# A selective-scan kernel: in every second unit, h times C goes through PE and ACT in place of DVE

## Chip, cores and metric

The kernel runs on one core of a Trainium2 chip. The metric is device time in microseconds (us) of one execution. The core has five engines with a queue each, which run their instructions in order and wait on semaphores: PE (matrix products into PSUM), ACT (activations), DVE (vector operations), POOL (elementwise operations, SBUF only) and SP (here only DMAs).

## The reference

A Mamba block, a layer norm and a routed mixture of experts on 4 x 256 tokens of width 256; only the Mamba block's scan is touched. With 512 inner channels and 16 states, cut to what matters:

```
dt = softplus(x_ssm[..., -1:] * dt_w[:, 0] + dt_b)
A = -exp(A_log)
def step(h, (dt_t, B_t, C_t, u_t)):
    dA = exp(dt_t[..., None] * A)
    h = dA * h + (dt_t * u_t)[..., None] * B_t[:, None, :]
    y_t = sum(h * C_t[:, None, :], axis=-1) + D_param * u_t
y = y * silu(z);  out = y @ out_proj_w.T + residual
```

B and C are the same for all channels and differ by token and state.

## The kernel before, in words

The scan works on tiles of 128 channels (partitions) by 1024 tokens (4 sequences of 256, in columns). There are 4 quarters q of 128 channels and 16 states, so 64 units u = 16 q + k. What one unit passes through:

- ACT, `decay`: exp(dt * A) of the unit into one of two pairs of PSUM banks, `pair(0)` and `pair(1)` (4 KB per partition each). It waits until the scan two units earlier is done.
- POOL, `dbu_unit`: dt * u * B into one of four buffers of `dbu`; it waits until the scan four units earlier is done.
- DVE, `scan`: the recurrence over the tokens (`tensor_tensor_scan`) from the decay and dbu into one of four buffers `hs`.
- PE, `c_bcast`: the state's row of C, broadcast to all partitions by a product with a selector, into the banks `pair(2)`; it waits until the product before has read them (`s_hc`).
- DVE, `times_c`: h times that row, in place. DVE's order is scan u, then product u - 1.
- PE, `y_add`: the product is added to y in the banks `pair(3)` by a product with the identity. PE's order is broadcast u, then y_add u - 1. `y_skip` adds D * u in four pieces a quarter.
- DVE, `gate_y`: after the quarter's last y_add, y times silu(z) leaves the banks; it comes behind scan 1 and product 0 of the next quarter.

Beside this the next quarter's dt is made in small steps. ACT does five activations of `softplus` between the decays of units 1 to 3 of a quarter. POOL corrects the low bits and adds (`low_bits`, two operations, `corrected`, `make_dt`) just before its dbu of units 5, 7 and 9, and makes dt * u (`make_dtu`) at the quarter's end. All orders are written out by hand, partly as loops of the engines (`Fori`) over groups of four units.

Ahead of the scan PE ends the input projection, runs `keep_warm` (five float32 products of 512 columns with the identity) and thereby raises `s_warm`; DVE then zeroes the first columns of the decay banks (a memset, `s_zero`), makes the first dbu itself and begins scan 0. Meanwhile ACT computes silu(z) for the last two channel quarters, from banks 6 and 7 and then another pair. A second `keep_warm` runs ahead of the first y_add. The last unit's product is done in two halves, followed by the output projection; the load of the experts' weights waits for scan 62.

Of the kernel before, what the change touches and what calls it, by code (L numbers as in the profile page):

```python
# [104 lines left out]

def build(nc, x, w_in, params, w_out, e_bias, w_shared, w_exp, ident_d, sel_row_d, sel_c_d, sums_d, iotas_d, out):
    with ExitStack() as ctx:
# [343 lines left out]
        def _(pe):  # L451
# [91 lines left out]
            for q in range(NQ):  # L543
                for k in range(4):
                    u = NS * q + k
                    c_bcast(k, (s_hc, u) if u else (s_c3, 1))
                    if u == 0:
                        keep_warm(WARM_SCAN, 7, xc[:, 0, 0:HALF], HALF)
                    if k == 1 and q:
                        pe.wait_ge(s_yz, q)  # L550
                    if u:
                        y_add((k - 1) % 4, (s_hc, u), first=(k == 1), last=(k == 0))
                    if u == 1:
                        pe.wait_ge(s_dd, 1)
                    if k == 3:
                        y_skip(q, 0)
                with pe.Fori(1, 4) as j:
                    for k in range(4):
                        c_bcast(4 * j + k, (s_hc, 4 * j + (NS * q + k)))
                        y_add((k - 1) % 4, (s_hc, 4 * j + (NS * q + k)))  # L560
                        if k == 2:
                            y_skip(q, j)
# [257 lines left out]
        def _(act):  # L820
# [98 lines left out]
            for q in range(NQ):  # L919
                act.wait_ge(s_dt, q + 1)  # L920
                for k in range(4):
                    u = NS * q + k
                    decay(q, k, k % 2, (s_scan, u - 1) if u >= 2 else (s_zero, 1))
                    if k and q + 1 < NQ:
                        softplus(q + 1, ((), (0,), (1, 2), (3, 4))[k])
                with act.Fori(1, 4) as j:
                    for k in range(4):
# [809 lines left out]
```

## Time and profile before

| | |
|---|---|
| time, median of 3 runs (lowest to highest) | 624.23 us (622.73 to 629.76) |
| the profiled execution: its time | 622.1 us |
| its span, first to last instruction | 620.3 us |
| busy in the span | PE 524.1, DVE 488.1, POOL 382.9, ACT 302.4 us |
| mean granted TensorE clock | 0.979 of full speed |

The scan fills the stretch from 54.57 to about 270 us of the span. The rest, some 350 us, is the norms, the routing and the experts, and the change doesn't touch it. Busy shares are means over stages with different limits; the rows below are from the scan, except where a form of instruction is found elsewhere only. In a timeline a row gives start and duration in us, engine and line, operation, output<-inputs, count; an "idle before" in brackets names what ended it.

### The profile page before, as it was taken

The numbers are of one execution on the slowest core, as the hardware profiler recorded it, in microseconds if no ns is written. First come the engines' busy times: TensorE is split into PE (matmuls) and PEld (weight loads), VectorE is DVE, ScalarE is ACT, GpSimd is POOL, SyncE is SP. The second block draws the span as 40 slices with busy tenths as digits, with TensorE's granted clock in tenths as the row PEclk, the third lists the DMA queues.
The fourth block names the chain that finished last, engine by engine and source line by source line (L and its number), as shares of the span: only waits on it lengthen the run. The fifth ranks groups of instructions, "written<-read, shape, count | busy, mean of one in ns | idle before, by whom it ended". The sixth has DMA issues, their size and how long they took to land.

```text
span 620.3 us, 9351 instructions
## 1 busy us (share of the span) xinstructions
PE 524.1 (84%) x2673; PEld 283.9 (46%) x2673; DVE 488.1 (79%) x936; ACT 302.4 (49%) x422; POOL 382.9 (62%) x278
## 2 busy tenths in 40 slices
PE   5997877677677767789899889999999999999493
PEld 5753322222223223257578634555555554555272
DVE  5979999999999999978787346767767776777364
ACT  2669433633633323321735545666666666666112
POOL 1706999799799967430210336777777776776343
PEclk9999899999999999999999989999999999999888
DMA  7027400000000000079116295333233332333293
GB/s 211 1 81 296 173 1 1 0 1 0 1 0 1 0 0 0 0 282 386 37 42 249 86 379 217 93 105 111 89 101 106 104 104 93 106 100 97 74 425 113
DMA packets 20329, 66.13 MB, mean 107 GB/s; under 512 B 5276, under 2 KB 8778, under 8 KB 18748
## 3 DMA queue, kind: packets, MB, share of 16 engines
q1 hardware_dynamic: 10508, 42.76, 18.0%
q0 software_dynamic: 7680, 21.51, 11.2%
q10 hardware_dynamic: 2096, 1.31, 0.7%
q8 instruction: 22, 0.36, 0.2%
q14 instruction: 23, 0.19, 0.1%
HBM read 54.75 MB, written 12.91 MB: 109 GB/s over the span
## 4 chain that ended last, share of the span: by engine, by line
PE 38%; DVE 11%; issue 7%; DMA 7%; POOL 5%; ACT 1%; SPq 1%; DVEq 0%; POOLq 0%; ACTq 0%
PE ps L758 13%; PE ps L781 11%; PE ps L771 4%; DVE hs L1336 3%; POOL dbu L1099 3%; DMA yall<-expert_rows 3%; DMA xg<-token_rows,gidx 3%; DVE hs L1330 3%; PE ps L745 3%; PE ps L609 2%; PE ps L651 2%; PE ps L567 1%; PE ps L455 1%; POOL expert_rows L1178 1%; POOL xg L1171 1%
## 5 line engine op out<-in xcount | busy, mean ns | idle before, releaser
L1099 POOL TENSOR_TENSOR dbu<-dtu,bbc 128x1024 f32<-128x1024 f32 x63 | 147.9, 2375 | 34.9 <-DVE dtu L1346 21.6
L1330 DVE TENSOR_TENSOR_SCAN hs<-ps,dbu 128x1024 f32<-128x1024 f32 x64 | 145.5, 2275 | 1.5 <-ACT ps L914 1.0
L914 ACT ACTIVATE ps<-dt,a_sb 128x1020 f32<-128x1020 f32 x64 | 71.2, 1114 | 124.4 <-DVE hs L1330 124.1
L1042 ACT COPY second<-wexp 128x1216 f32 x80 | 96.5, 1206 | 57.2 <-PE ps L781 57.1
L537 PE MATMUL ps<-hs,idn 128*128 128x512 f32 x252 | 121.8, 606 | 1.6 <-DVE sz L1340 1.6
L1178 POOL DMA_INDIRECT expert_rows<-yb,sidx x80 | 81.2, 1015 | 49.3 <-issue 30.1
L758 PE MATMUL ps<-wexp,xt 128*64 x320 | 109.0, 462 | 1.9 <-ACT xt L1028 1.2
L758 PE MATMUL ps<-second,xt 128*64 128x352 f32 x320 | 109.0, 463 | 0.0
L1171 POOL DMA_INDIRECT xg<-token_rows,gidx x80 | 78.2, 978 | 48.4 <-issue 20.7
L525 PE MATMUL ps<-c,selc 96*128 96x512 bf16 x128 | 39.1, 387 | 58.0 <-DVE hs L1336 58.0
L781 PE MATMUL ps<-wexp,hT 88*64 x320 | 86.8, 395 | 0.0
L781 PE MATMUL ps<-second,hT 88*64 88x256 f32 x320 | 86.8, 395 | 0.0
L1615 DVE COPY hT<-ps 88x256 f32<-88x256 f32 x80 | 33.6, 420 | 53.9 <-PE ps L771 53.8
L1336 DVE TENSOR_TENSOR hs<-hs,ps 128x1024 f32<-128x1024 f32 x63 | 74.8, 1187 | 0.0
L1589 DVE SCALAR_TENSOR_TENSOR ht<-ps,xg,sgt 64x176 f32<-64x176 f32 x160 | 64.0, 400 | 9.9 <-ACT sgt L1034 6.0
L537 PEld LDWEIGHTS ps<-hs,idn 128*128 128x128 f32 x252 | 48.4, 193 | 43.2 <-issue 31.5
L758 PEld LDWEIGHTS ps<-wexp,xt 128*64 128x64 f32 x320 | 43.6, 137 | 39.3 <-issue 27.3
L525 PEld LDWEIGHTS ps<-c,selc 96*128 (+1 forms) x128 | 7.5, 97 | 104.7 <-issue 75.6
L781 PEld LDWEIGHTS ps<-wexp,hT 88*64 88x64 f32 x320 | 37.4, 136 | 25.3 <-issue 13.9
L758 PEld LDWEIGHTS ps<-second,xt 128*64 128x64 f32 x320 | 43.7, 137 | 0.0
L1028 ACT COPY xt<-ps 128x256 f32<-128x256 f32 x80 | 29.8, 373 | 25.4 <-PE ps L745 25.4
L1608 DVE COPY yb<-ps 128x256 f32<-128x256 f32 x80 | 34.0, 425 | 4.5 <-PE ps L781 2.1
(213 smaller groups left out, 779.9 us busy)
## 6 DMA issues: line engine op xcount, KB each, us to landing
wexp<-w_exp SPq DMA_DIRECT2D x32, 608.0 KB, 10.3
bbc<-b_scratch SPq DMA_DIRECT2D x4, 2048.0 KB, 7.1
yall<-expert_rows SPq DMA_DIRECT2D x8, 1024.0 KB, 12.3
xg<-token_rows,gidx POOLq DMA_INDIRECT x80
expert_rows<-yb,sidx POOLq DMA_INDIRECT x80, 2.4
wraw<-w_shared SPq DMA_DIRECT2D x3, 384.0 KB, 3.5
x_sb<-x SPq DMA_DIRECT2D x2, 512.0 KB, 4.5
win<-w_in SPq DMA_DIRECT2D x2, 512.0 KB, 7.8
```

Source lines behind the costliest of these rows:

```text
L525: mm = nc.tensor.matmul(ps[:, 4 + h, :], lhs, c3[:, h * HALF:(h + 1) * HALF], start=True, stop=True)
L537: mm = nc.tensor.matmul(ps[:, 6 + h, :], idn[:], hs[:, slot, h * HALF:(h + 1) * HALF], start=first, stop=last, skip_group_check=True)
L758: mm = nc.tensor.matmul(ps[h * HR:(h + 1) * HR, GUB[j % 2], 0:GU], xt[:, j % 2, k * P + h * HR:k * P + (h + 1) * HR], second[:, j % WBUF, ...
L781: mm = nc.tensor.matmul(ps[h * HR:(h + 1) * HR, YBB[j % 2], 0:D], hT[0:HI, j % 2, k * P + h * HR:k * P + (h + 1) * HR], second[0:HI, j % W ...
L914: nc.scalar.activation(dst, src, ACT.Exp, scale=sc).then_inc(s_da, 1)
L1042: nc.scalar.copy(second[:, j % WBUF, :], wexp[:, bass.ds(at, WE)]).then_inc(s_sec, 1)
L1099: nc.gpsimd.tensor_tensor(dbu[:, slot, :], dtu[:, q % 2, :], src, ALU.mult).then_inc(s_dbu, 1)
L1171: nc.gpsimd.indirect_dma_start(xg[:, j % XG, :], None, rows_d, bass.IndirectOffsetOnAxis(gidx[:, j:j + 1], 0)).then_inc(s_gat[j % XG], 16)
L1178: nc.gpsimd.indirect_dma_start(y_d, bass.IndirectOffsetOnAxis(sidx[:, j % YB:j % YB + 1], 0), yb[:, j % YB, :], None, bounds_check=YROWS - ...
L1330: nc.vector.tensor_tensor_scan(hs[:, slot4, :], pair(slot2), dbu[:, slot4, :], 0.0, ALU.mult, ALU.add).then_inc(s_scan, 1)
L1336: nc.vector.tensor_tensor(hs[:, slot4, :], hs[:, slot4, :], pair(2), ALU.mult).then_inc(s_hc, 1)
L1589: last = nc.vector.scalar_tensor_tensor(out=ht[rows, j % 2, :], in0=ps[rows, GUB[j % 2], I:GU], scalar=xg[rows, j % XG, bass.ds(e + D, 1)] ...
```

## The change

Of the 64 units the even ones up to 60 are turned, the others stay direct. In a turned unit PE transposes h in eight blocks of 128 tokens into the banks that otherwise hold the broadcast of C (`turn_h`). There a partition is a token, and C is one number per partition: ACT multiplies by it while it copies the blocks to a new buffer `hct` (`turned_times_c`). PE adds the blocks to y by products with `hct` as weights and the identity as moving data, which turns them back (`y_add_turned`). C by tokens, `token_c`, is made once ahead of the scan: PE transposes xs (`c_turned`) and ACT copies it. `c_turned` stands ahead of the first `keep_warm` and waits for the third silu(z), which frees bank 7. DVE does the product only in direct units.

Softplus of the next quarter has six steps on ACT, each behind a turned unit (0, 2, ... 10 of the quarter); the sixth, 1 - w, replaces one of POOL's two operations in `low_bits`. POOL's three dt steps stand before its dbu of units 12, 13 and 14, and the first of them waits for all six steps. The loops are written out.

```diff
+UNITS = NS * NQ
+def turned(u):
+    return u % 2 == 0 and u < UNITS - 2
+def turned_upto(u):
+    return sum(turned(v) for v in range(u + 1))
+def direct_upto(u):
+    return u + 1 - turned_upto(u)
+def softplus_steps(q):
+    return 5 + 6 * (q - 1) if q else 0
...
-            selrow = sbs("selrow", [NX, P])
+            token_c = sbs("token_c", [P, NT, NS])
...
+            hct = sbs("hct", [P, 2, TOK])
...
-            def c_bcast(n, wait):
-                pe.wait_ge(*wait)
+            def c_turned():
+                pe.wait_ge(s_z, 3)
+                for t in range(NT):
+                    mm = nc.tensor.transpose(ps[:, 7, t * NX:(t + 1) * NX], xs[:, t * P:(t + 1) * P], idn[0:NX, 0:NX])
+                mm.then_inc(s_ctp, 1)
+            def c_bcast(u):
                 for h in range(NH):
-                    lhs = selc[:, n, :] if not in_loop(n) else selc[:, bass.ds(n, 1), :].rearrange("p a b -> p (a b)")
-                    mm = nc.tensor.matmul(ps[:, 4 + h, :], lhs, c3[:, h * HALF:(h + 1) * HALF], start=True, stop=True)
+                    if turned(u - 1):
+                        pe.wait_ge(s_ev, 2 * turned_upto(u - 1) - 1 + h)
+                    else:
+                        pe.wait_ge(s_hc, direct_upto(u - 1))
+                    mm = nc.tensor.matmul(ps[:, 4 + h, :], selc[:, u % NS, :], c3[:, h * HALF:(h + 1) * HALF], start=True,
+                                          stop=True)
                 mm.then_inc(s_cb, 1)
             def y_skip(q, piece):
-                cols = bass.ds(piece * QUARTER, QUARTER) if in_loop(piece) else slice(piece * QUARTER, (piece + 1) * QUARTER)
+                cols = slice(piece * QUARTER, (piece + 1) * QUARTER)
                 nc.tensor.matmul(pair(3)[:, cols], ddiag[:, q, :], xc[:, q, cols], start=False, stop=False,
                                  skip_group_check=True)
-            def y_add(slot, wait, first=False, last=False):
-                pe.wait_ge(*wait)
+            def y_add(u):
+                pe.wait_ge(s_hc, direct_upto(u))
                 for h in range(NH):
-                    mm = nc.tensor.matmul(ps[:, 6 + h, :], idn[:], hs[:, slot, h * HALF:(h + 1) * HALF],
-                                          start=first, stop=last, skip_group_check=True)
+                    mm = nc.tensor.matmul(ps[:, 6 + h, :], idn[:], hs[:, u % 4, h * HALF:(h + 1) * HALF],
+                                          start=False, stop=(u % NS == NS - 1), skip_group_check=True)
                 mm.then_inc(s_y, 1)
+            def turn_h(u):
+                pe.wait_ge(s_scan, u + 1)
+                if u:
+                    pe.wait_ge(s_hc, direct_upto(u - 1))
+                for t in range(NT):
+                    mm = nc.tensor.transpose(ps[:, 4 + t // TPH, t % TPH * P:(t % TPH + 1) * P],
+                                             hs[:, u % 4, t * P:(t + 1) * P], idn[:])
+                    if t % TPH == TPH - 1:
+                        mm.then_inc(s_tr, 1)
+            def y_add_turned(u):
+                if u % NS == 0 and u:
+                    pe.wait_ge(s_yz, u // NS)
+                for t in range(NT):
+                    if t % TPH == 0:
+                        pe.wait_ge(s_ev, 2 * turned_upto(u) - 1 + t // TPH)
+                    mm = nc.tensor.matmul(ps[:, 6 + t // TPH, t % TPH * P:(t % TPH + 1) * P],
+                                          hct[:, u // 2 % 2, t * P:(t + 1) * P], idn[:],
+                                          start=(u % NS == 0 and t % TPH == 0), stop=False, skip_group_check=True)
+                mm.then_inc(s_y, 1)
+            c_turned()
             keep_warm(WARM_SOFTPLUS, 0, xc[:, 0, 0:HALF], HALF).then_inc(s_warm, 1)
             pe.wait_ge(s_z, NQ)
...
+            pe.wait_ge(s_c3, 1)
+            keep_warm(WARM_SCAN, 6, xc[:, 0, 0:HALF], HALF)
+            turn_h(0)
+            c_bcast(1)
+            y_add_turned(0)
+            pe.wait_ge(s_dd, 1)
+            for u in range(1, UNITS - 3, 2):
+                if u % NS == NS - 1:
+                    y_add(u)
+                    turn_h(u + 1)
+                else:
+                    turn_h(u + 1)
+                    y_add(u)
+                if u % NS in (3, 5, 7, 9):
+                    y_skip(u // NS, (u % NS - 3) // 2)
+                c_bcast(u + 2)
+                y_add_turned(u + 1)
+            c_bcast(UNITS - 2)
+            y_add(UNITS - 3)
+            c_bcast(UNITS - 1)
+            y_add(UNITS - 2)
...
                 if 3 in steps:
-                    nc.scalar.activation(sp_relu[:], row, ACT.Relu, scale=sc, bias=bi).then_inc(act_sp, 1)
-                if 4 in steps:
                     act.wait_ge(act_sp, n + 3)
                     nc.scalar.activation(sp_abs[:], sp_w[:], ACT.Ln).then_inc(act_sp, 1)
+                if 4 in steps:
+                    nc.scalar.activation(sp_relu[:], row, ACT.Relu, scale=sc, bias=bi).then_inc(act_sp, 1)
+                if 5 in steps:
+                    act.wait_ge(act_sp, n + 5)
+                    nc.scalar.activation(sp_w[:], sp_w[:], ACT.Identity, scale=-1.0, bias=1.0).then_inc(act_sp, 1)
...
+            act.wait_ge(s_ctp, 1)
+            nc.scalar.copy(token_c[:], ps[:, 7, 0:NT * NX].rearrange("p (t n) -> p t n", t=NT)[:, :, NS:2 * NS])
             nc.scalar.preload_act_table_set("natural_log_exp_and_others")
...
+            def decay(u):
+                q = u // NS
+                if u % NS == 0:
+                    act.wait_ge(s_dt, q + 1)
+                if u >= 2:
+                    act.wait_ge(s_scan, u - 1)
+                dst = pair(u % 2).rearrange("p (b s) -> p b s", b=BATCH)[:, :, 1:SEQ]
                 src = dt[:, q % 2, :].rearrange("p (b s) -> p b s", b=BATCH)[:, :, 1:SEQ]
-                sc = a_sb[:, bass.ds(n + NS * q, 1)] if in_loop(n) else a_sb[:, NS * q + n:NS * q + n + 1]
-                nc.scalar.activation(dst, src, ACT.Exp, scale=sc).then_inc(s_da, 1)
+                nc.scalar.activation(dst, src, ACT.Exp, scale=a_sb[:, u:u + 1]).then_inc(s_da, 1)
+            def turned_times_c(u):
+                if u >= 4:
+                    act.wait_ge(s_y, u - 3)
+                for t in range(NT):
+                    if t % TPH == 0:
+                        act.wait_ge(s_tr, 2 * turned_upto(u) - 1 + t // TPH)
+                    ins = nc.scalar.activation(hct[:, u // 2 % 2, t * P:(t + 1) * P],
+                                               ps[:, 4 + t // TPH, t % TPH * P:(t % TPH + 1) * P], ACT.Copy,
+                                               scale=token_c[:, t, u % NS:u % NS + 1])
+                    if t % TPH == TPH - 1:
+                        ins.then_inc(s_ev, 1)
             act.wait_ge(s_zero, 1)
             act.wait_ge(s_a, 1)
             act.wait_ge(s_xdt, 1)
...
+            for u in range(3):
+                decay(u)
+            for u in range(0, UNITS - 2, 2):
+                turned_times_c(u)
+                if u // NS + 1 < NQ and u % NS < 12:
+                    softplus(u // NS + 1, (u % NS // 2,))
+                decay(u + 3)
+                if u + 4 < UNITS:
+                    decay(u + 4)
...
             def low_bits(q):
...
+                pool.wait_ge(act_sp, softplus_steps(q) + 6)
+                nc.gpsimd.tensor_tensor(sp_exp[:], sp_w[:], sp_exp[:], ALU.add).then_inc(s_cor, 1)
             def corrected(q):
-                pool.wait_ge(act_sp, 5 * q + 4)
                 pool.wait_ge(s_cor, 2 * q + 1)
-                nc.gpsimd.tensor_tensor(sp_relu[:], sp_relu[:], sp_exp[:], ALU.subtract).then_inc(s_cor, 1)
+                nc.gpsimd.tensor_tensor(sp_relu[:], sp_relu[:], sp_exp[:], ALU.add).then_inc(s_cor, 1)
...
             for q in range(NQ):
                 pool.wait_ge(s_dtu, q + 1)
...
+                for k in range(NS):
                     if q == 0 and k % 4 == 0:
                         pool.wait_ge(s_bbc, 4 * k + 16)
...
+                    if q + 1 < NQ and k in (12, 13, 14):
+                        (low_bits, corrected, make_dt)[k - 12](q + 1)
+                    if q or k:
+                        dbu_unit(NS * q + k)
                 if q + 1 < NQ:
                     make_dtu(q + 1)
...
-            def scan(slot2, slot4, u, wait_y):
+            def scan(u):
                 dve.wait_ge(s_da, u + 1)
...
+                if u:
+                    dve.wait_ge(s_dbu, u)
+                else:
+                    dve.wait_ge(s_dbu0, 1)
+                if u >= 4:
+                    if turned(u - 4):
+                        dve.wait_ge(s_tr, 2 * turned_upto(u - 4))
+                    else:
+                        dve.wait_ge(s_y, u - 3)
+                nc.vector.tensor_tensor_scan(hs[:, u % 4, :], pair(u % 2), dbu[:, u % 4, :], 0.0,
                                              ALU.mult, ALU.add).then_inc(s_scan, 1)
...
+            def times_c(u):
+                dve.wait_ge(s_scan, u + 1)
+                dve.wait_ge(s_cb, direct_upto(u))
+                nc.vector.tensor_tensor(hs[:, u % 4, :], hs[:, u % 4, :], pair(2), ALU.mult).then_inc(s_hc, 1)
...
             dve.wait_ge(s_c3, 1)
...
+            for u in range(UNITS):
+                scan(u)
+                if u and not turned(u - 1):
+                    times_c(u - 1)
+                if u % NS == 1 and u > 1:
+                    gate_y(u // NS - 1)
```

## Rows read from the trace of the kernel before

**Rows 1.** Stretches: start:end, us; busy us (count) of PE, PEld, DVE, ACT, POOL; clock, DMA.
```profile
108.00:162.00 54.00, 39.14 (x104) 15.37 (x104) 54.00 (x34) 23.03 (x22) 49.42 (x22) 1.00 0.00 0
```

**Rows 2.** Timeline of DVE in the scan: start us, duration us, line, operation, count.
```profile
54.57 4.47 DVE L1330 TENSOR_TENSOR_SCAN hs<-ps,dbu 128x1024 f32<-128x1024 f32 x2
...
108.07 2.28 DVE L1330 TENSOR_TENSOR_SCAN hs<-ps,dbu 128x1024 f32<-128x1024 f32 x1
110.27 1.19 DVE L1336 TENSOR_TENSOR hs<-hs,ps 128x1024 f32<-128x1024 f32 x1
111.38 2.28 DVE L1330 TENSOR_TENSOR_SCAN hs<-ps,dbu 128x1024 f32<-128x1024 f32 x1
...
114.70 1.21 DVE L1340 TENSOR_TENSOR sz<-ps,sz 128x1024 f32<-128x1024 f32 x1
115.83 2.27 DVE L1330 TENSOR_TENSOR_SCAN hs<-ps,dbu 128x1024 f32<-128x1024 f32 x1
...
267.15 2.27 DVE L1330 TENSOR_TENSOR_SCAN hs<-ps,dbu 128x1024 f32<-128x1024 f32 x1
```

**Rows 3.** POOL: its dbu by line (busy us, mean ns), then its timeline.
```profile
L1099 POOL TENSOR_TENSOR dbu<-dtu,bbc 128x1024 f32<-128x1024 f32 x63 | 147.9, 2375 | 34.9 <-DVE dtu L1346 21.6
...
82.32 16.23 POOL L1099 TENSOR_TENSOR dbu<-dtu,bbc 128x1024 f32<-128x1024 f32 x7
...
117.02 2.77 POOL L1103 TENSOR_SCALAR sp_w<-sp_w 128x1024 f32<-128x1024 f32 x1 [4.23 <-ACT sp_abs L882]
```

**Rows 4.** PE: transposes of one line (ns min/median/max), then PE's timeline.
```profile
L708 PE MATMUL ps<-idn,sumsT x16: 272/273/328, 319.9 to 345.2; 128*128 128x128 f32 x16
...
111.52 0.60 PE L525 MATMUL ps<-c,selc 96*128 96x512 bf16 x2 [0.91 <-DVE hs L1336]
...
344.34 1.09 PE L708 MATMUL ps<-idn,sumsT 128*128 128x128 f32 x8
345.27 2.84 PE L455 MATMUL ps<-idn 128*128 128x128 f32 x24
```

**Rows 5.** ACT: two scaled copies of 512 columns, timeline; their line's durations (ns).
```profile
14.94 1.27 ACT L834 ACTIVATE xnh<-ps,par 128x512 fp32r<-128x512 f32 x2 [2.81 <-PE ps L467]
...
L834 ACT ACTIVATE xnh<-ps,par x4: 677/681/688, 10.8 to 15.5; 128x512 fp32r<-128x512 f32 x4
```

**Rows 6.** Timeline of ACT around softplus steps of the next quarter.
```profile
113.69 1.11 ACT L914 ACTIVATE ps<-dt,a_sb 128x1020 f32<-128x1020 f32 x1
114.75 1.23 ACT L879 ACTIVATE sp_relu<-xdt,par 128x1024 f32<-128x1024 f32 x1
115.88 1.05 ACT L882 ACTIVATE sp_abs<-sp_w 128x1024 f32<-128x1024 f32 x1
```

**Rows 7.** Timeline of PE, ACT and DVE ahead of the scan.
```profile
47.19 4.45 PE L455 MATMUL ps<-xc,idn 128*128 128x512 f32 x10
...
49.37 1.94 ACT L861 ACTIVATE sz<-ps 128x1024 f32<-128x1024 f32 x2
...
51.82 0.07 DVE L1351 MEMSET ps<- 128x8 f32 x1 [0.90 <-PE ps L455]
51.88 2.56 DVE L1354 TENSOR_TENSOR dbu<-dtu,bbc 128x1024 f32<-128x1024 f32 x1
```

**Rows 8.** PE after idle stretches (timeline), then four successive stretches with granted clock.
```profile
60.21 0.61 PE L525 MATMUL ps<-c,selc 96*128 96x512 bf16 x2 [3.84 <-DVE hs L1336]
...
74.44 0.70 PE L525 MATMUL ps<-c,selc 96*128 96x512 bf16 x2 [1.89 <-DVE hs L1336]
...
61.00:62.00 1.00, 1.00 (x3) 0.40 (x2) 1.00 (x1) 1.00 (x2) 0.28 (x1) 0.58 0.96 410
62.00:63.00 1.00, 1.00 (x3) 0.19 (x1) 1.00 (x2) 1.00 (x2) 0.00 (x0) 0.50 1.07 459
63.00:64.00 1.00, 1.00 (x3) 0.15 (x3) 1.00 (x2) 1.00 (x2) 0.72 (x1) 0.50 0.16 66
64.00:65.00 1.00, 1.00 (x4) 0.67 (x3) 1.00 (x1) 0.18 (x1) 1.00 (x1) 0.72 0.00 0
```

More of the change, by code:

```diff
@@ L209, in build @@
             ones = sbr("ones", [P, NT * E])
+        selrow = token_c[0:NX, :, :].rearrange("p t n -> p (t n)")
         sfc = rt[:, 9, :]
@@ L382, in _ @@
             load_w_in(1)
-            sp.dma_start(selrow[:], sel_row_d).then_inc(s_sel, 16)
+            sp.dma_start(selrow, sel_row_d).then_inc(s_sel, 16)
             sp.dma_start(selc[:], sel_c_d).then_inc(s_sel, 16)
@@ L513, in _ @@
                 pe.wait_ge(s_xs[h], 1)
-                mm = nc.tensor.matmul(ps[:, 2 + h, :], selrow[:], xs[:, h * HALF:(h + 1) * HALF], start=True, stop=True)
+                mm = nc.tensor.matmul(ps[:, 2 + h, :], selrow, xs[:, h * HALF:(h + 1) * HALF], start=True, stop=True)
             mm.then_inc(s_dtb, 1)
@@ L541, in _ @@
+            c_turned()
             keep_warm(WARM_SOFTPLUS, 0, xc[:, 0, 0:HALF], HALF).then_inc(s_warm, 1)
             pe.wait_ge(s_z, NQ)
[L543 to L562, printed above, removed]
+            pe.wait_ge(s_c3, 1)
@@ L918, in _ @@
             act.wait_ge(s_xdt, 1)
[L919 to L927, printed above, removed]
-                        decay(q, 4 * j + k, k % 2, (s_scan, 4 * j + (NS * q + k - 1)))
+            for u in range(3):
[7 more added lines that the diff above has]
+                    decay(u + 4)
             def w_high(slot, wait_load, wait_down):
@@ L1093, in make_dtu, with dbu_unit @@
                 nc.gpsimd.tensor_tensor(dtu[:, q % 2, :], dt[:, q % 2, :], xc[:, q, :], ALU.mult).then_inc(s_dtu, 1)
[L1095 to L1099 removed]
+            def dbu_unit(u):
+                if u >= 4:
+                    pool.wait_ge(s_scan, u - 3)
+                nc.gpsimd.tensor_tensor(dbu[:, u % 4, :], dtu[:, u // NS % 2, :], bbc[:, u % NS, :],
+                                        ALU.mult).then_inc(s_dbu, 1)
             def low_bits(q):
[L1102 to L1105 removed]
+                pool.wait_ge(act_sp, softplus_steps(q) + 6)
+                nc.gpsimd.tensor_tensor(sp_exp[:], sp_w[:], sp_exp[:], ALU.add).then_inc(s_cor, 1)
             def corrected(q):
[L1108 removed]
                 pool.wait_ge(s_cor, 2 * q + 1)
[L1110 removed]
+                nc.gpsimd.tensor_tensor(sp_relu[:], sp_relu[:], sp_exp[:], ALU.add).then_inc(s_cor, 1)
             def make_dt(q):
[L1113 removed]
                 pool.wait_ge(s_cor, 2 * q + 2)
@@ L1314, in corrected @@
             def corrected(q):
[L1315 removed]
+                dve.wait_ge(act_sp, 5)
                 dve.wait_ge(s_cor, 2 * q + 1)
@@ L1322, in make_dt @@
                 nc.vector.tensor_tensor(dt[:, q % 2, :], sp_relu[:], sp_abs[:], ALU.add).then_inc(s_dt, 1)
-            def scan(slot2, slot4, u, wait_y):
+            def scan(u):
                 dve.wait_ge(s_da, u + 1)
-                first = not wait_y and u == 0
-                dve.wait_ge(s_dbu0 if first else s_dbu, 1 if first else u)
-                if wait_y:
-                    dve.wait_ge(s_y, u - 3)
-                nc.vector.tensor_tensor_scan(hs[:, slot4, :], pair(slot2), dbu[:, slot4, :], 0.0,
+                if u:
+                    dve.wait_ge(s_dbu, u)
+                else:
+                    dve.wait_ge(s_dbu0, 1)
+                if u >= 4:
+                    if turned(u - 4):
[3 more added lines that the diff above has]
+                nc.vector.tensor_tensor_scan(hs[:, u % 4, :], pair(u % 2), dbu[:, u % 4, :], 0.0,
                                              ALU.mult, ALU.add).then_inc(s_scan, 1)
-            def times_c(slot4, u1):
-                dve.wait_ge(s_scan, u1)
-                dve.wait_ge(s_cb, u1)
-                nc.vector.tensor_tensor(hs[:, slot4, :], hs[:, slot4, :], pair(2), ALU.mult).then_inc(s_hc, 1)
+            def times_c(u):
+                dve.wait_ge(s_scan, u + 1)
+                dve.wait_ge(s_cb, direct_upto(u))
+                nc.vector.tensor_tensor(hs[:, u % 4, :], hs[:, u % 4, :], pair(2), ALU.mult).then_inc(s_hc, 1)
             def gate_y(q):
@@ L1355, in _ @@
             dve.wait_ge(s_c3, 1)
-            for q in range(NQ):
-                for k in range(4):
-                    u = NS * q + k
-                    scan(k % 2, k, u, u >= 4)
-                    if u:
-                        times_c((k - 1) % 4, u)
-                    if k == 1 and q:
-                        gate_y(q - 1)
-                for k in range(4):
-                    scan(k % 2, k, NS * q + 4 + k, True)
-                    times_c((k - 1) % 4, NS * q + 4 + k)
-                with dve.Fori(2, 4) as j:
-                    for k in range(4):
-                        scan(k % 2, k, 4 * j + (NS * q + k), True)
-                        times_c((k - 1) % 4, 4 * j + (NS * q + k))
+            for u in range(UNITS):
[4 more added lines that the diff above has]
+                    gate_y(u // NS - 1)
             for h in range(NH):
```

41 lines of the change are left out of this document (7 added, 34 removed).

## Prediction

> **What bounds the kernel now.** I first read the stretches: in 108 to 162 us, one whole quarter of the scan, DVE is busy 54.00 of 54 us, while PE has 39, ACT 23 and POOL 49 [rows 1]. So the scan runs at DVE's pace, and POOL is close behind it. Then the timeline of DVE [rows 2]: what counts is the distance from one start to the next (the slot), because neighbours overlap a little. A scan takes a slot of 110.27 - 108.07 = 2.20 us, a product with C 111.38 - 110.27 = 1.11, a gating of y 115.83 - 114.70 = 1.13. From the first scan's start (54.57) to the last one's (267.15) are 212.6 us. They are 63 scans (138.6), 62 products (68.8) and 3 gatings (3.4), 210.8 in all, so that only 1.8 us of waiting are left. What a product saves is therefore worth its whole slot, until another engine is late.
>
> The other queues matter for that. POOL's dbu lasts 2.37 us, and seven take 16.23, a slot of (16.23 - 2.37) / 6 = 2.31 [rows 3]. It runs at most four units ahead, since dbu has four buffers, and it makes the next quarter's dt between the dbus. Already now it stands 4.23 us until ACT has finished softplus, before its first dt step [rows 3]. That wait is free today: it comes after dbu 4 of the quarter, and POOL then still has time to come back.
>
> **Part 1: products removed.** Units 0, 2, ... 60 are turned: 31 products leave DVE, 31 x 1.11 = 34.4 us. Two units then take 2 x 2.20 + 1.11 = 5.51 us in place of 6.62. With no waiting the first to last scan would take 138.6 + 31 x 1.11 + 3.4 = 176.4 us.
>
> **Part 2: the turned path itself.** In a pair, PE turns h with 8 transposes, adds a direct unit, broadcasts C for the next one and turns the product back with 8 float32 products of 128 columns (16 records). From rows: a transpose lasts 0.27 us and 8 take 1.09, a slot of (1.09 - 0.27) / 7 = 0.117, so the fourth is done 0.62 after the first starts; 24 records of 128 columns take 2.84 us, so 16 take 1.9 [rows 4]. A y_add's four records of 512 columns take 4 x 4.45 / 10 = 1.78 [rows 7], a broadcast 0.60 with its tail [rows 4]. That is 0.94 + 1.78 + 0.60 + 1.9 = 5.2 us at most; a y_skip, two records of 256 columns, adds some 0.4 in half of the pairs, less the tail. It just fits under 5.51.
>
> ACT does 8 scaled copies of 128 columns, a form that no row shows. Two copies with a scale from SBUF, 512 columns from PSUM, last 0.68 each and are 1.27 - 0.68 = 0.59 apart [rows 5]; at 0.85 ns a column (the 1020 columns of a decay take 1.11 [rows 6], 512 take 0.68) 128 columns would last 0.36 and be 0.26 apart. The decay's slot, 114.75 - 113.69 = 1.06 [rows 6], cut to 128 columns, gives 0.30. I take 0.28, between the same operation (0.26) and the decay; 0.26 is the lower end and 0.36, no overlap at all, the upper. With a softplus step (slot 115.88 - 114.75 = 1.13) and two decays, a pair on ACT is 8 x 0.28 + 1.13 + 2.12 = 5.5 us: as long as DVE's pair, so it just fits.
>
> The banks of C are shared, so the path is a chain. Count from the start of a product on DVE. The next PE work on these banks starts 1.25 later (110.27 to 111.52 [rows 2, 4]), the first half is turned at 1.87, ACT starts at 1.9 and has a free slot again at 1.9 + 2.24 = 4.15. The broadcast for the next product follows by 4.7, and DVE wants it at 5.51. So neither this wait nor the decays (4.15 + 1.13 + 1.11 = 6.4, wanted at 6.6) stop DVE in a plain pair. At a quarter's seam PE adds y before it turns h: 1.8 later, which makes a decay about 0.45 late, twice; the first decays of the scan cost about 0.3. Together 1.2 us.
>
> **Part 3: softplus spread and moved, which is the important one.** ACT's softplus now has six steps, one behind each turned unit, the last behind unit 10 of the quarter. POOL's three dt steps move from before dbu 5, 7 and 9 to before dbu 12, 13 and 14, and the first waits for that sixth step. Queued behind it on POOL is dbu 12, and behind that DVE's scan 12. From the start of the product of unit 9: ACT is through unit 10's copies at 4.15, the step (1.05, like the Ln [rows 6]) ends at 5.20, POOL starts 0.09 later as it does now (115.88 + 1.05 to 117.02 [rows 3, 6]), dbu 12 starts at 5.29 + 2.31 = 7.60, ends at 9.96, and scan 12 starts at about 10.06. DVE has only scan 11 to do in between and wants scan 12 at 1.11 + 2.20 = 3.31. **DVE stands 6.75 us.** It doesn't get free of POOL at once. Scan 13 waits for two POOL slots (4.62) where DVE needs 3.31: 1.31. Scan 14 the same against 2.20: 2.42. Scan 16 comes three POOL slots after scan 14 (dbu 15, dtu, dbu 16: 6.93) against 5.51: 1.42. Sum 11.9 us a quarter, in the three quarters that prepare a next one: **35.7 us**. POOL's saving (four dt steps in place of five) doesn't help, since POOL itself is waiting for ACT. At 0.26 or 0.36 a copy the stand is 0.16 shorter or 0.64 longer.
>
> So first to last scan: 176.4 + 35.7 + 1.2 = 213.3 us, against 212.6. The saving is used up; only the last quarter, which prepares nothing, keeps its 8 us or so, and the others lose as much.
>
> **Part 4: the start.** Before the warm-up that releases the decay banks, PE now waits for the third silu of z and transposes C. Today that warm-up starts at 47.19, takes 4.45, and DVE's memset follows at 51.82, then the first dbu (2.56) and scan 0 [rows 2, 7]. The third silu ends at about 50.4 (two take 1.94 from 49.37). The transposes (8 x 0.117) put the warm-up at 51.39, its end at 55.84 and the memset at 56.02: scan 0 is 4.2 us late. Nothing covers this, since DVE's queue is empty then. PE also idles from about 47.3 to 50.45. In this trace the granted clock fell to 0.50 (1.2 GHz) just after PE came back from 3.84 us and from 1.89 us of idling, and not after the 0.91 us before a broadcast [rows 4, 8]. In the first case it stood at 0.58, 0.50, 0.50 and 0.72 in four successive us, a loss of 1.70 us of PE's time. With 3.1 us of idling between two cases that fell I take the fall: 4.2 + 1.7 = 5.9 us; 4.2 without it.
>
> New buffers, token_c in the place of selrow, and code written out in place of loops I cost at nothing: no wait in the scan names a loop's branch, and the rest of the program is written out already. From scan 63 on nothing changes, and the expert loads move with it.
>
> **Sum.** +0.7 in the scan, +5.9 ahead of it: +6.6 us. The profiled execution (622.1) would be 628.7; it is the lowest of the times shown, so on the median, 624.2, I say 631.
>
> **Rivals.** (1) *ACT becomes the bound.* If the copies don't overlap (0.36), a pair on ACT is 8 x 0.36 + 1.13 + 2.12 = 6.13 us, 0.62 more than DVE's, in 15 pairs with softplus: 9.3 us, and 1.9 for the longer stands: 624.2 + 6.6 + 11.2 = 642. It decides once a copy takes more than about 0.28. For it: the sum fits with no margin. Against it: the row of the same operation says 0.26. One product is 1.11 us on DVE and some 2.2 on ACT. The Trainium skill (ScalarE: Activation LUTs, Rules for kernel authors) has a rule against this change: multiplications belong on VectorE and not on ScalarE. By that rule a turned unit would lose 2.2 - 1.1 = 1.1 us wherever ACT sets the pace; by the rows it loses nothing where DVE does, since ACT is busy 23 of 54 us now [rows 1]. (2) *Faster: POOL counts only as throughput.* If the last softplus step were done before POOL has finished dbu 11, POOL's quarter would be 20 slots of 2.31 = 46.2 us against DVE's 8 x 5.51 + 1.13 = 45.2, and the scan would take 3 x 46.2 + 43 = 182 us: 212.6 - 182 = 31 less, 5.9 back at the start, 624.2 - 25 = 599. It decides at 6.75 us: by so much earlier POOL would have to start. The order of ACT's queue speaks against it. (3) *The start is hidden* (the memset doesn't hang on the late warm-up after all): 624.2 + 0.7 = 625.
>
> **How the numbers follow.** Forecast 0.65, rival 1 0.15, rival 2 0.10, rival 3 0.10. The forecast's own bounds are 4.2 + 0.7 - 0.5 = +4.4 us (no clock fall, stands 3 x 0.16 shorter) to about +12 (half of what rival 1 adds). A difference under 1%, 6.2 us, is what a measurement here can't tell from none; I put 0.6 of the forecast above it. Slower: 0.65 x 0.6 + 0.15 = 0.54; within 1%: 0.26 + 0.10 = 0.36; faster: 0.10. The range reaches from rival 3 (625) to 640, so into rival 1, and leaves out rival 2 and the upper part of rival 1.
>
> **What would show it.** In the profile after: first scan at 59 to 61 us; in quarters 0 to 2 one idle stretch of DVE of 6 to 8 us before scan 12, ended by POOL's dbu, and shorter ones before scans 13, 14 and 16; a POOL wait of some 10 us for ACT's last softplus step; pairs of 5.5 us elsewhere, and a last quarter of 43 us. The forecast is wrong if DVE's idle time by POOL is near 0, or if it is ACT's decays or copies that DVE waits for in every pair.

## The result and the profile after

The changed kernel takes 629.93 us (median of 15 runs, 627.92 to 632.20), the kernel before beside it 625.67 us (15 runs, 622.62 to 629.76). The ratio is 1.0058, with a 95% interval of 1.0031 to 1.0086: 1.9 to 5.4 us slower, inside the 1% that I called no change. The forecast was 631.

The profiled execution of the changed kernel took 630.88 us, with a span of 629.0. Against the span before, 620.3, that is 8.7 us more. Three stretches divide it. To the start of scan 0: 61.15 - 54.57 = +6.58. From there to the start of the last scan: 213.39 against 212.58, +0.81. Behind it, where the code is the same: 354.46 against 353.15, +1.31. Of the first stretch, 1.53 lies already ahead of the last in_proj product (46.96 before, 48.49 after), so that the change's own part of it is 5.05. That product starts anywhere from 46.36 to 48.51 in the ten profiles shown here and below, and at 48.43 in experiment 7, which turns no unit. The two kernels' changed parts therefore differ by 5.05 + 0.81 = 5.9 us. The rest of the 8.7, the 1.53 and the 1.31, is within the scatter: behind the last scan, where the code is the same in all ten profiles, six took 352.4 to 354.5 us at a granted clock of 0.97 or 0.98, and four 356.8 to 360.0 at 0.95 or 0.96. The executions of the kernel before that ran beside the experiments took either 621.1 to 624.7 us, at a mean clock of 0.976 or more, or 626.4 to 630.5, at 0.972 or less, and its profiled one (622.1 us, 0.979) is among the shorter.

First the scan on DVE, to be held against [rows 2] (timeline; start, duration, then the idle time before and what ended it):

```profile
80.53 4.46 DVE L1402 TENSOR_TENSOR_SCAN hs<-ps,dbu 128x1024 f32<-128x1024 f32 x2
84.91 1.20 DVE L1408 TENSOR_TENSOR hs<-hs,ps 128x1024 f32<-128x1024 f32 x1
86.02 4.47 DVE L1402 TENSOR_TENSOR_SCAN hs<-ps,dbu 128x1024 f32<-128x1024 f32 x2
90.40 1.20 DVE L1408 TENSOR_TENSOR hs<-hs,ps 128x1024 f32<-128x1024 f32 x1
91.51 2.28 DVE L1402 TENSOR_TENSOR_SCAN hs<-ps,dbu 128x1024 f32<-128x1024 f32 x1
100.46 2.29 DVE L1402 TENSOR_TENSOR_SCAN hs<-ps,dbu 128x1024 f32<-128x1024 f32 x1 [6.66 <-issue]
102.66 1.20 DVE L1408 TENSOR_TENSOR hs<-hs,ps 128x1024 f32<-128x1024 f32 x1
105.07 2.29 DVE L1402 TENSOR_TENSOR_SCAN hs<-ps,dbu 128x1024 f32<-128x1024 f32 x1 [1.21 <-issue]
109.69 2.29 DVE L1402 TENSOR_TENSOR_SCAN hs<-ps,dbu 128x1024 f32<-128x1024 f32 x1 [2.33 <-POOL dbu L1178]
111.89 1.20 DVE L1408 TENSOR_TENSOR hs<-hs,ps 128x1024 f32<-128x1024 f32 x1
116.74 2.29 DVE L1402 TENSOR_TENSOR_SCAN hs<-ps,dbu 128x1024 f32<-128x1024 f32 x1 [1.45 <-issue]
```

A pair now takes 86.02 - 80.53 = 5.49 us: the products are gone and nothing is late. But scans 12, 13, 14 and 16 stand for 6.66, 1.21, 2.33 and 1.45 us, and the next two quarters repeat it to within 0.1. Three of the four name no releaser ("issue"). Who it is shows on POOL (timeline, against [rows 3]):

```profile
82.89 2.37 POOL L1178 TENSOR_TENSOR dbu<-dtu,bbc 128x1024 f32<-128x1024 f32 x1 [0.81 <-DVE hs L1402]
95.73 2.35 POOL L1184 TENSOR_TENSOR sp_exp<-sp_w,sp_exp 128x1024 f32<-128x1024 f32 x1 [10.47 <-ACT sp_w L946]
98.03 2.34 POOL L1178 TENSOR_TENSOR dbu<-dtu,bbc 128x1024 f32<-128x1024 f32 x1
```

POOL has done dbu 11 at 85.26 and then stands 10.47 us for the sixth softplus step of ACT. Only then come the dt step and dbu 12, which ends at 98.03 + 2.34 = 100.37; scan 12 starts at 100.46. The whole bill of DVE for this is one row of the groups by line: of its 35.7 us of idle time 27.8 + 7.0 = 34.8 are POOL's, as the timeline shows for the unnamed ones, and 0.8 ACT's. POOL's own is one row of the waits (us in total, times, longest):

```profile
L1402 DVE TENSOR_TENSOR_SCAN hs<-ps,dbu 128x1024 f32<-128x1024 f32 x64 | 144.2, 2279 | 35.7 <-issue 27.8 <-POOL dbu L1178 7.0 <-ACT ps L982 0.8
```
```profile
POOL sp_exp L1184 <- ACT sp_w L946: 31.3, 3, 10.5
```

The windows of a whole middle quarter and of the last one, which prepares nothing (columns as in [rows 1]):

```profile
116.74:174.19 57.45, 45.81 (x255) 32.49 (x253) 45.58 (x26) 39.99 (x87) 46.37 (x21) 0.93 0.00 1
231.64:274.54 42.90, 38.85 (x233) 28.34 (x231) 42.90 (x24) 30.36 (x71) 34.80 (x15) 1.00 0.00 1
```

The middle quarter holds the same 16 units that took 54.1 us before, in 57.45 (174.19 - 116.74), and DVE is idle for 57.45 - 45.58 = 11.87 of it. In the last quarter DVE is never idle.

ACT in two pairs (timeline): eight copies in 2.17, a softplus step, two decays, and a short wait for PE's transposes.

```profile
81.48 2.17 ACT L991 ACTIVATE hct<-ps,token_c 128x128 f32<-128x128 f32 x8 [0.38 <-PE ps L582]
83.49 1.10 ACT L940 ACTIVATE sp_abs<-sp_w 128x1024 f32<-128x1024 f32 x1
84.44 2.19 ACT L982 ACTIVATE ps<-dt,a_sb 128x1020 f32<-128x1020 f32 x2
86.97 2.17 ACT L991 ACTIVATE hct<-ps,token_c 128x128 f32<-128x128 f32 x8 [0.34 <-PE ps L582]
```

It works 5.15 of the 5.49 us from one set of copies to the next and waits 0.34. Last, the start: PE, then DVE (timelines, against [rows 7]), then two single microseconds with PE's granted clock, as in [rows 8].

```profile
48.49 0.39 PE L507 MATMUL ps<-xnh,winl 128*128 128x512 f32 x1
52.12 0.68 PE L550 MATMUL ps<-idn,xs 33*128 33x33 f32 x8 [3.24 <-ACT sz L921]
52.73 9.69 PE L480 MATMUL ps<-xc,idn 128*128 128x512 f32 x18
```
```profile
59.16 0.07 DVE L1423 MEMSET ps<- 128x8 f32 x1 [6.25 <-PE ps L480]
59.23 1.80 DVE L1426 TENSOR_TENSOR dbu<-dtu,bbc 128x1024 f32<-128x1024 f32 x1
61.15 6.65 DVE L1402 TENSOR_TENSOR_SCAN hs<-ps,dbu 128x1024 f32<-128x1024 f32 x3
```
```profile
53.00:54.00 1.00, 1.00 (x2) 0.48 (x2) 0.00 (x0) 0.99 (x2) 1.00 (x1) 0.50 1.16 492
57.00:58.00 1.00, 1.00 (x4) 0.41 (x3) 0.00 (x0) 0.00 (x0) 1.00 (x2) 1.00 0.09 33
```

PE idles 3.24 us for the third silu, its clock then stands at 0.50 (1.2 GHz) from 53 to 56 us, and the memset comes 10.67 us after the start of the last in_proj product, where it came 51.82 - 46.96 = 4.86 after it.

### The profile page after: what moved, and what is told of

It reads as the page before. It is cut to its first block, busy times and chain, and to the rows that moved or that the text cites. A ratio compares the mean times of both kernels' runs of the same rounds, so it can differ in the third digit from the quotient of the medians.

```text
span 629.0 us, 10404 instructions
## 1 busy us (share of the span) xinstructions
PE 545.3 (87%) x3239; PEld 349.2 (56%) x3239; DVE 454.4 (72%) x905; ACT 367.7 (58%) x674; POOL 373.2 (59%) x275
## 3 DMA queue, kind: packets, MB, share of 16 engines
q10 hardware_dynamic: 2096, 1.31, 0.7%
## 4 chain that ended last, share of the span: by engine, by line
PE 48%; DVE 15%; POOL 11%; issue 9%; DMA 9%; ACT 6%; SPq 1%; DVEq 0%; POOLq 0%; ACTq 0%
PE ps L818 11%; PE ps L841 10%; DVE hs L1402 5%; POOL dbu L1178 4%; DMA xg<-token_rows,gidx 4%; DMA yall<-expert_rows 3%; PE ps L831 3%; PE ps L572 3%; PE ps L507 3%; PE ps L594 3%; DVE hs L1408 3%; ACT hct L991 2%; PE ps L805 2%; PE ps L480 2%; PE ps L582 2%
## 5 line engine op out<-in xcount | busy, mean ns | idle before, releaser
L1402 DVE TENSOR_TENSOR_SCAN hs<-ps,dbu 128x1024 f32<-128x1024 f32 x64 | 144.2, 2279 | 35.7 <-issue 27.8
L991 ACT ACTIVATE hct<-ps,token_c 128x128 f32<-128x128 f32 x248 | 67.4, 387 | 23.0 <-PE ps L582 23.0
L572 PE MATMUL ps<-hs,idn 128*128 128x512 f32 x128 | 65.6, 638 | 3.9 <-DVE hs L1408 3.9
L594 PEld LDWEIGHTS ps<-idn,hct 128*128 128x128 f32 x496 | 61.7, 196 | 3.3 <-issue 0.2
L594 PE MATMUL ps<-idn,hct 128*128 128x128 f32 x496 | 61.7, 279 | 0.0
L582 PE MATMUL ps<-idn,hs 128*128 128x128 f32 x248 | 35.4, 290 | 29.5 <-DVE hs L1408 28.6
L582 PEld LDWEIGHTS ps<-idn,hs 128*128 128x128 f32 x248 | 29.0, 149 | 35.5 <-issue 34.4
```

Source lines behind the costliest of these rows:

```text
L572: mm = nc.tensor.matmul(ps[:, 6 + h, :], idn[:], hs[:, u % 4, h * HALF:(h + 1) * HALF], start=False, stop=(u % NS == NS - 1), skip_group_c ...
L582: mm = nc.tensor.transpose(ps[:, 4 + t // TPH, t % TPH * P:(t % TPH + 1) * P], hs[:, u % 4, t * P:(t + 1) * P], idn[:])
L594: mm = nc.tensor.matmul(ps[:, 6 + t // TPH, t % TPH * P:(t % TPH + 1) * P], hct[:, u // 2 % 2, t * P:(t + 1) * P], idn[:], start=(u % NS = ...
L991: ins = nc.scalar.activation(hct[:, u // 2 % 2, t * P:(t + 1) * P], ps[:, 4 + t // TPH, t % TPH * P:(t % TPH + 1) * P], ACT.Copy, scale=to ...
L1402: nc.vector.tensor_tensor_scan(hs[:, u % 4, :], pair(u % 2), dbu[:, u % 4, :], 0.0, ALU.mult, ALU.add).then_inc(s_scan, 1)
```

## The experiments

The theory of the prediction: DVE's saving is real, and the late sixth softplus step takes it back through POOL; the start costs a further 5 us. Experiments 1 to 5 and 7 each move one of these; 6 and 8 try what the prediction had costed at nothing, the loops, and how much room ACT has.

**1. Softplus one pair earlier.** Undoes a part of the move and nothing else. Diff against the changed kernel:

```
-                if u // NS + 1 < NQ and u % NS < 12:
-                    softplus(u // NS + 1, (u % NS // 2,))
+                v = u + 2
+                if u == 0:
+                    softplus(1, (0, 1))
+                elif v // NS + 1 < NQ and v % NS < 12:
+                    softplus(v // NS + 1, (v % NS // 2,))
```

> The changed kernel with ACT's softplus steps one pair of units earlier (behind unit 14 of the quarter before and units 0 to 8; the first quarter does two steps behind unit 0). Theory (the saving is given back where POOL waits for the last softplus step): that step ends one pair, 5.5 us, earlier, so DVE's stand before scan 12 falls from 6.6 to about 1.1 us in three quarters, the smaller ones (1.2, 2.3, 1.45) stay: 16 us less than the changed kernel, ratio to the kernel before about 0.98. Rival (ACT's copies or PE's turning set the pace, POOL's wait only hides that): nothing gained, ratio 1.006.

Measured: 616.84 us, ratio to the kernel before 0.9818 (0.9757 to 0.9879); first to last scan 197.10 us, 16.3 shorter than in the changed kernel. DVE and POOL (timelines):

```profile
96.28 2.29 DVE L1405 TENSOR_TENSOR_SCAN hs<-ps,dbu 128x1024 f32<-128x1024 f32 x1 [1.20 <-issue]
```
```profile
91.52 2.37 POOL L1187 TENSOR_TENSOR sp_exp<-sp_w,sp_exp 128x1024 f32<-128x1024 f32 x1 [4.99 <-ACT sp_w L946]
```

POOL's wait falls from 10.47 by one pair, 5.5, to 4.99, and DVE's stand before scan 12 from 6.66 to 1.20. The smaller ones (1.23, 2.33, 1.44) stay, as they come from POOL's own pace.

**2. Softplus two pairs earlier.** The same edit with `v = u + 4`, and two steps at u = 0 and at u = 2.

> The same, two pairs earlier (behind units 12 and 14 of the quarter before and 0 to 6; the first quarter does two steps each behind units 0 and 2). Theory: the last step is done before POOL has finished dbu 11, POOL no longer waits for ACT, and only its throughput is left, some 1.5 us before scan 16: about 30 us less than the changed kernel, less 1 to 2 for the crowded first pairs, ratio about 0.96. Rival (ACT or PE sets the pace): ratio 1.006, or less than half of the 30 us.

Measured: 604.44 us, ratio 0.9644 (0.9590 to 0.9699); first to last scan 183.05, 30.3 shorter than in the changed kernel. POOL and DVE (timelines):

```profile
82.59 2.36 POOL L1181 TENSOR_TENSOR dbu<-dtu,bbc 128x1024 f32<-128x1024 f32 x1 [0.81 <-DVE hs L1405]
84.91 2.37 POOL L1187 TENSOR_TENSOR sp_exp<-sp_w,sp_exp 128x1024 f32<-128x1024 f32 x1
87.24 2.36 POOL L1181 TENSOR_TENSOR dbu<-dtu,bbc 128x1024 f32<-128x1024 f32 x1
```
```profile
106.03 2.29 DVE L1405 TENSOR_TENSOR_SCAN hs<-ps,dbu 128x1024 f32<-128x1024 f32 x1 [1.47 <-issue]
```

POOL no longer waits for ACT, and of the four stands one is left, 1.47 us before scan 16: there POOL's throughput limits. This is rival 2's condition, and nearly its 182 us. The medians show 13.1 us of experiment 1's 16.3 and 25.5 of these 30.3: in both profiles the part behind the last scan took longer, 358.36 and 359.08 us at a granted clock of 0.95, against 354.46 at 0.97 in the changed kernel's.

**3. The start.** The warm-up that frees the decay banks again comes before the transposes of C on PE, and ACT loads its table before it copies C.

```
-            c_turned()
             keep_warm(WARM_SOFTPLUS, 0, xc[:, 0, 0:HALF], HALF).then_inc(s_warm, 1)
+            c_turned()
...
+            nc.scalar.preload_act_table_set("natural_log_exp_and_others")
...
-            nc.scalar.preload_act_table_set("natural_log_exp_and_others")
```

> The changed kernel with the transposes of C behind the warm-up that releases the decay banks, and ACT's table load ahead of the copy of token_c. Theory: the first scan starts within 0.5 us of where it started before, seen from the end of the input projection, about 5 us earlier than in the changed kernel, and all of that arrives at the end: ratio about 0.998 to 1.000. Rival (the late start is hidden or given back later): ratio stays at 1.006.

Measured: 625.63 us, ratio 1.0002 (0.9966 to 1.0038). PE and DVE (timelines):

```profile
47.17 0.39 PE L507 MATMUL ps<-xnh,winl 128*128 128x512 f32 x1
47.41 4.45 PE L480 MATMUL ps<-xc,idn 128*128 128x512 f32 x10
```
```profile
52.03 0.07 DVE L1423 MEMSET ps<- 128x8 f32 x1 [0.43 <-PE ps L480]
52.09 3.02 DVE L1426 TENSOR_TENSOR dbu<-dtu,bbc 128x1024 f32<-128x1024 f32 x1
55.25 6.65 DVE L1402 TENSOR_TENSOR_SCAN hs<-ps,dbu 128x1024 f32<-128x1024 f32 x3
69.01 1.22 DVE L1408 TENSOR_TENSOR hs<-hs,ps 128x1024 f32<-128x1024 f32 x1 [1.59 <-PE ps L559]
```

The memset is back at 4.86 us after the last in_proj product, as before; scan 0 follows 8.08 after it (7.61 before, 12.66 in the changed kernel). So 4.6 of the 5.05 us are recovered at scan 0. In this profile 1.1 of them are lost again behind it: first to last scan takes 214.46 us, as DVE waits 1.59 for PE's broadcast of C at 69 us (0.27 in the changed kernel); PE's granted clock had stood at 0.50 from 60 to 66 us. From the last in_proj product to the last scan 3.5 us are left, and the ratios, 1.0058 and 1.0002, say 3.5 as well, though their intervals leave that uncertain by almost 3.

**4. Both (2 and 3).**

> Softplus two pairs earlier and the start put right, together. Theory: the two are independent and add up, 34 us less than the changed kernel, ratio about 0.95; pairs of 5.5 us on DVE. Rival (once POOL doesn't hold it back, ACT or PE does): ratio not under 0.97.

Measured: 596.88 us (593.79 to 602.90, four executions), ratio 0.9513 (0.9442 to 0.9583; it leaves out the longest); first to last scan 184.55, scan 0 begins 8.07 after the last in_proj product. The two costs add up: from the last in_proj product to the last scan experiment 2 takes 29.9 us less than the changed kernel, experiment 3 takes 3.5 less and this one 33.4 less. This version is faster than both kernels, by about 30 us against the one before.

**5. The clock at the start.** The changed kernel with three more warm-up products in front of the transposes of C, so that PE idles less while it waits for the silu: `+            keep_warm(3, 0, xc[:, 0, 0:HALF], HALF)`. One execution.

> The changed kernel with three more products of 512 columns on PE ahead of the wait for the third silu, so that PE doesn't idle there (their result isn't used). Theory: the order of the start stays late, but the granted clock doesn't fall behind the wait, and the memset that follows the warm-up comes 1.7 us earlier, seen from the end of the input projection. Rival (the clock is not the reason for the longer warm-up): it comes at the same time.

Measured: 627.46 us in that one run. PE (timeline) and the granted clock of one microsecond:

```profile
48.73 2.74 PE L480 MATMUL ps<-xc,idn 128*128 128x512 f32 x6
52.14 0.69 PE L550 MATMUL ps<-idn,xs 33*128 33x33 f32 x8 [0.67 <-ACT sz L922]
```
```profile
53.00:54.00 1.00, 1.00 (x3) 0.43 (x3) 0.00 (x0) 0.99 (x3) 0.99 (x1) 1.00 0.96 410
```

With 0.67 us of idling in place of 3.24 the clock stays at 1.00 from 52 to 59 us. The memset comes 8.98 us after the last in_proj product, so of the changed kernel's 5.81 us of lateness 8.98 - 4.86 = 4.12 is the order of the work and 10.67 - 8.98 = 1.69 the clock: the prediction had 4.2 and 1.7. Both profiles are single ones; the last section has two in which the clock cost more.

**6. The loops alone.** The kernel before with its four loops over the units written out (`for j in range(1, 4)` in place of `Fori(1, 4)`, and so on), nothing else.

> The kernel before with its loops written out, no unit turned and softplus where it was. Theory: written-out code costs and gives nothing, ratio 1.000 within 0.3%. Rival (the loops' end, or loading more instructions, has a price): ratio off 1 by 0.5% or more.

Measured: 626.12 us against 624.07 beside it, ratio 1.0020 (0.9977 to 1.0063). No cost of the loops shows, within 0.6%.

**7. The late softplus alone.** The kernel of experiment 6 with no unit turned, all products still on DVE, but softplus in six steps behind units 2 to 12 and POOL's dt steps before dbu 12, 13 and 14.

```
...
-                    if k and q + 1 < NQ:
-                        softplus(q + 1, ((), (0,), (1, 2), (3, 4))[k])
+                    if k == 2 and q + 1 < NQ:
+                        softplus(q + 1, (0,))
...
+                        if k % 2 == 0 and 4 * j + k <= 12 and q + 1 < NQ:
+                            softplus(q + 1, ((4 * j + k) // 2 - 1,))
...
-                    if q + 1 < NQ and k in (5, 7, 9):
-                        (low_bits, corrected, make_dt)[(k - 5) // 2](q + 1)
...
+                        if q + 1 < NQ and k < 3:
+                            (low_bits, corrected, make_dt)[k](q + 1)
...
```

> The kernel before, written out, no unit turned, but softplus in six steps behind the decays of units 2, 4, ... 12 and POOL's dt steps before dbu 12, 13 and 14, as the change has them. Theory: the late schedule costs by itself: POOL starts about 2.2 us after scan 10, dbu 12 comes 2.6 us late for scan 12, then 1.3, 1.3 and 0.3 before scans 13, 14 and 16, 5.5 us a quarter, 16 in all: ratio about 1.026. Rival (only the turned path stops DVE): ratio 1.000.

Measured: 639.47 us against 624.07, ratio 1.0237 (1.0171 to 1.0303); first to last scan 227.94, +15.4. DVE and POOL (timelines):

```profile
97.79 2.29 DVE L1338 TENSOR_TENSOR_SCAN hs<-ps,dbu 128x1024 f32<-128x1024 f32 x1 [2.59 <-issue]
```
```profile
93.04 2.36 POOL L1115 TENSOR_TENSOR sp_exp<-sp_w,sp_exp 128x1024 f32<-128x1024 f32 x1 [9.77 <-ACT sp_w L891]
```

Without a single transposed unit POOL waits 9.77 us, and DVE stands 2.59, 1.21 and 1.22 us before scans 12, 13 and 14, in each of three quarters to within 0.1. So the loss belongs to the late step and not to the turned path. It is smaller than 35.7 since DVE, with its products, needs 3.31 us for every unit and is later itself.

**8. More work for ACT.** The changed kernel with each decay written as four instructions of 255 columns.

```
-                nc.scalar.activation(dst, src, ACT.Exp, scale=a_sb[:, u:u + 1]).then_inc(s_da, 1)
+                for b in range(BATCH):
+                    ins = nc.scalar.activation(dst[:, b, :], src[:, b, :], ACT.Exp, scale=a_sb[:, u:u + 1])
+                ins.then_inc(s_da, 1)
```

> The changed kernel with each decay of ACT written as four instructions of 255 columns (one for each sequence) in place of one of 1020; what is computed is the same. By the rows of before an element of a line takes 0.85 ns on ACT, 1020 of them 0.87 us, against a slot of 1.06: some 0.19 us of every instruction is not columns. Three more instructions to a decay, two decays to a pair: 6 x 0.19 = 1.15 us of ACT more. Theory (ACT has almost no room in pairs with a softplus step): there ACT's pair becomes 8 x 0.255 + 1.13 + 2.12 + 1.15 = 6.44 us against DVE's 5.49, so DVE waits some 0.95 us for decays in about 15 pairs: +14 us over the changed kernel, first to last scan about 227, ratio to the kernel before 1.03; in pairs without softplus (5.3) nothing is late. Rival (ACT has room, since it is busy 368 of 629 us in the whole): at most 2 us more than the changed kernel, first to last scan 213 to 216, ratio about 1.007.

Measured: 647.21 us against 627.64, ratio 1.0324 (1.0248 to 1.0400); first to last scan 225.96, 12.6 more than in the changed kernel. ACT and DVE (timelines):

```profile
79.01 1.14 ACT L937 ACTIVATE sp_w<-sp_exp 128x1024 f32<-128x1024 f32 x1
79.96 3.33 ACT L983 ACTIVATE ps<-dt,a_sb 128x255 f32<-128x255 f32 x8
83.14 2.24 ACT L993 ACTIVATE hct<-ps,token_c 128x128 f32<-128x128 f32 x8
85.14 1.18 ACT L940 ACTIVATE sp_abs<-sp_w 128x1024 f32<-128x1024 f32 x1
```
```profile
79.95 1.20 DVE L1410 TENSOR_TENSOR hs<-hs,ps 128x1024 f32<-128x1024 f32 x1
81.73 4.47 DVE L1404 TENSOR_TENSOR_SCAN hs<-ps,dbu 128x1024 f32<-128x1024 f32 x2 [0.59 <-ACT ps L983]
86.12 1.19 DVE L1410 TENSOR_TENSOR hs<-hs,ps 128x1024 f32<-128x1024 f32 x1
```

ACT runs from step to step in 85.14 - 79.01 = 6.13 us without a gap, and DVE's pair is 86.12 - 79.95 = 6.17 in place of 5.49, with a wait for a decay in each. The pair on ACT is a little shorter than the 6.44 that I had expected, mostly because this softplus step takes a slot of 79.96 - 79.01 = 0.95 us and not 1.13. So an engine that is busy 58% of the changed kernel's span (367.7 us) has some 0.3 us of room in these pairs. The waits put down to ACT have grown from 0.8 us to eighteen with 13.3:

```profile
DVE hs L1404 <- ACT ps L983: 13.3, 18, 1.2
```

Three of them, 1.21 each before scan 13, are POOL's as in the changed kernel (in the first quarter its dbu ended at 108.25, ACT's last decay at 107.72, and the scan began at 108.34), which leaves 9.7 to ACT. The stand before scan 12 is 0.5 longer too, 7.17, 7.10 and 7.11 us, since ACT's sixth step comes later. That is 9.7 - 0.8 + 1.5 = 10.4 of the 12.6; the rest wasn't followed.

## Why the prediction was right, and where it was off

**Bound and saving (right).** A pair of 5.49 us against 5.51, a last quarter of 42.9 against 43: the 31 products were worth their whole slot wherever nothing else was late.

**The turned path (right, at the lower end).** I took 0.28 us as a copy's slot. Eight take 2.15 to 2.17 and one 0.387 on average over all 248, so the slot is (2.16 - 0.387) / 7 = 0.253: the end that the 512-column copies gave [rows 5] and not the decay's. With it the eight cost 0.23 us less than forecast, the softplus step 0.18 less (a slot of 0.95 in place of 1.13) and the decays 0.07 more, which left ACT 0.34 us of room where I had forecast none. Rival 1's mechanism exists, as experiment 8 shows, but the copies didn't reach its price. The rule in the Trainium skill (ScalarE: Activation LUTs, Rules for kernel authors) that multiplications belong on VectorE doesn't hold in this place: eight copies cost ACT 2.0 us where DVE's product took 1.1, and experiment 4, with 31 of them on ACT, is 4.9% faster than before.

**The softplus chain (right).** Stands of 6.75, 1.31, 2.42 and 1.42 were forecast, and 6.66, 1.21, 2.33 and 1.45 came; 35.7 us in three quarters were forecast, and 34.8 of DVE's idle row are POOL's; POOL's wait "of some 10 us" was 10.47. First to last scan: 213.3 forecast, 213.39 measured. That this agrees to 0.1 is luck: DVE was busy 177.5 us of it against the 176.4 that I added up, and idle 35.9 against 35.7 + 1.2. Experiments 1 and 2 show the cause by taking it away in two steps, experiment 7 by putting it alone into the kernel before.

**The start (right in kind, 0.9 us too large in the sum).** Order 4.2 and clock 1.7 were 4.12 and 1.69; the second is partly luck, as by the same subtraction the clock cost 12.27 - 8.98 = 3.3 us in experiment 1's profile and 2.7 in experiment 2's. But I moved the first dbu along at its old 2.56 us, and it took 1.80: by the time the late memset let DVE begin, POOL was nearly through its own dbus, while the old 2.56 had been measured beside POOL's running ones (the last section has the figures). Scan 0 was 5.05 late and not 5.9. Rival 3 (start hidden) fell with experiment 3.

**The size of the whole (mis-sized).** The sum said +6.6, the two profiles' changed parts +5.9, and the timed runs +1.9 to +5.4. The step that was off is the last one, "I put 0.6 of the forecast above" 1%: a sum of 6.6 against a bound of 6.2 was a coin's toss at most, and 0.9 of it was the mis-sized start. The median forecast came within 1.1 us of 629.93 also because the kernel before ran 1.4 us slower beside it than the 624.23 that I added to. No experiment took up the remaining 2 us between the profiles and the medians; the profiled execution of before was 3.6 us under its median of 625.67, that of after 1.0 over its own.

## What to carry to other kernels

When work leaves the engine that sets the pace, look at once at what the next engine in line waits for: here POOL's old wait of 4.23 us for ACT was free only while DVE was slow, and the same edit made that wait 10 us long. A chain of small steps on a third engine has to be early enough for the new pace, not the old one; moving six instructions two pairs ahead turned +0.6% into -3.6%. And count the room of an engine in the stretch where it is used, not over the span.

## What the runs showed of the hardware that I hadn't expected

**DVE and POOL slow each other in some operations only.** DVE's first dbu, whose two inputs both come from SBUF, took 2.56 us before and 3.02 in experiment 3 while POOL's dbus ran beside it all the time, 1.80 in the changed kernel, where POOL ended 0.71 us after its start, and 1.23 in experiment 1 with POOL idle. This fits a wait for the end of the dbu that POOL is in, and then the usual 1.2. As an estimate: before, POOL's first one began at 51.00 and takes 2.37, so DVE's would end at 51.00 + 2.37 + 1.2 = 54.57, and it ended at 54.44; in experiment 3, where POOL began at 51.68, at 55.25, and it ended at 55.11. POOL is held as well: its four dbus before took 10.28, and four others (at 100.94) 9.30. In experiment 5 DVE's dbu took 1.22 although POOL ran; there only POOL was held, with 7.98 us for three dbus in place of 6.95 (POOL before, then POOL and DVE in experiment 5):

```profile
51.00 10.28 POOL L1099 TENSOR_TENSOR dbu<-dtu,bbc 128x1024 f32<-128x1024 f32 x4 [21.64 <-DVE dtu L1346]
```
```profile
53.01 7.98 POOL L1179 TENSOR_TENSOR dbu<-dtu,bbc 128x1024 f32<-128x1024 f32 x3 [23.02 <-DVE dtu L1419]
```
```profile
57.55 1.22 DVE L1427 TENSOR_TENSOR dbu<-dtu,bbc 128x1024 f32<-128x1024 f32 x1
```

The scans and the products with C, which take one input from PSUM, last 2.28 and 1.20 us whether POOL works or stands. The Trainium skill (GPSIMD Engine Reference, Specifications) says that GpSimd shares its SBUF interfaces with VectorE, with contention when a VectorE instruction has two inputs from SBUF. The trace agrees, with 1.23 us alone and 2.56 to 3.02 beside POOL, and shows besides that either of the two can be held, or both.

**The clock at the start isn't the same from run to run.** Behind the same 3.2 us of idling it cost 1.7 us in the changed kernel's profile; in the profiles of experiments 1 and 2, which don't touch the start, the memset came 12.27 and 11.70 us after the last in_proj product, against 10.67. In experiment 1's the granted clock stood at 0.50 for five microseconds, from 53 to 58 us, in place of three.
